# Masked attention over 8192 x 8192: TensorE tiles of 32 columns in place of 64 for the feature sums and the bin counts

### Which function is being tuned?

```python
def _L0_gnn_ref(item_embs, entity_embs, adj, W, a):
    Wh, We = item_embs @ W, entity_embs @ W              # 8192 x 64 each
    scores = (Wh @ a[:64, 0])[:, None] + (We @ a[64:, 0])[None, :]
    e = jnp.where(scores > 0, scores, 0.2 * scores)
    e = jnp.where(adj > 0, e, -9000000000000000.0)       # adj: 8192 x 8192 int32
    attention = jax.nn.softmax(e, axis=1)
    return jax.nn.elu(attention @ entity_embs + item_embs)

h = jnp.maximum(_layernorm(x, axis=-1), 0.0)
x = x + _L0_gnn_ref(h, entity_embs, adj, W, a)
```

### What was edited?

`count` and `sum_features` make each matmul of 64 stationary columns into two of 32, that write the same 128 partitions of `acc` and `counts` in four strips. Each strip streams the same 512 columns of its half. `sum_weights` had strips of 32 already. The matmuls of 128 columns (transposes, spreads) and `total` stay.

```diff
--- before.py
+++ after.py
@@ -18,6 +18,7 @@
 HALVES = N // BANK
 HT = NT // HALVES
 BINS = 64
+STRIP = 32
 SLOPE = 0.2
 EPS = 1e-5
 PARTS = 4
@@ -767,8 +768,10 @@
                 wait_coded(pe, c)
 
                 for h in range(HALVES):
-                    last = pe.matmul(counts[h * BINS:(h + 1) * BINS, :], ladder[:, c, :],
-                                     codes[:, c % CODE_SLOTS, h * BANK:(h + 1) * BANK], start=first, stop=last_one)
+                    for k in range(0, BINS, STRIP):
+                        last = pe.matmul(counts[h * BINS + k:h * BINS + k + STRIP, :], ladder[:, c, k:k + STRIP],
+                                         codes[:, c % CODE_SLOTS, h * BANK:(h + 1) * BANK],
+                                         start=first, stop=last_one)
                 if last_one:
                     last.then_inc(counted, 1)
 
@@ -807,9 +810,10 @@
                     elif b > 1:
                         pe.wait_ge(merged, b - 1)
                 for h in range(HALVES):
-                    last = pe.matmul(acc[b % 2][h * F:(h + 1) * F, :], ent[:, s, :],
-                                     weights[:, s % W_SLOTS, h * BANK:(h + 1) * BANK],
-                                     start=(s == FIRST[b]), stop=(s + 1 == FIRST[b + 1]))
+                    for k in range(0, F, STRIP):
+                        last = pe.matmul(acc[b % 2][h * F + k:h * F + k + STRIP, :], ent[:, s, k:k + STRIP],
+                                         weights[:, s % W_SLOTS, h * BANK:(h + 1) * BANK],
+                                         start=(s == FIRST[b]), stop=(s + 1 == FIRST[b + 1]))
                 if s + 1 == FIRST[b + 1]:
                     last.then_inc(features_summed, 1)
```

### Where does the old version spend its time?

One profiled execution on the slowest core, in us unless ns is written; L12 is line 12 of the kernel. 1 busy time (PEld: TensorE's weight loads), 2 busy tenths in 40 slices (PEclk: granted clock), 3 DMA queues, 4 the chain that ended last, 5 costly groups with the idle time before them and its releaser, 6 DMA issues.

```text
span 168.0 us, 3171 instructions; the slowest of 8 cores (165.1 to 168.0 us)
## 1 busy us (share of the span) xinstructions
PE 140.8 (84%) x866; PEld 45.1 (27%) x866; DVE 138.7 (83%) x201; ACT 122.5 (73%) x131; POOL 92.0 (55%) x80
## 2 busy tenths in 40 slices
PE   0499487669788969986999999999999979999950
PEld 0346232432222221321313322332222212223120
DVE  0699679375987999989999996999999699979264
ACT  3144364585899489889999979989997678986211
POOL 3019800070551583537999932789993697996200
PEclk9999858987999999999999999999999999999997
DMA  3999999999999998999999999993000000000001
GB/s 99 232 277 328 317 313 339 334 329 304 348 322 320 337 320 291 343 322 297 346 335 309 333 326 331 337 346 157 0 6 0 0 0 0 0 6 0 0 0 62
DMA packets 10320, 36.39 MB, mean 217 GB/s; under 512 B 1216, under 2 KB 1472, under 8 KB 10304
## 3 DMA queue, kind: packets, MB, share of 16 engines
q1 hardware_dynamic: 10224, 36.18, 66.2%
q10 hardware_dynamic: 80, 0.02, 0.1%
HBM read 35.93 MB, written 0.26 MB: 215 GB/s over the span
## 4 chain that ended last, share of the span: by engine, by line
PE 47%; DMA 20%; ACT 11%; DVE 9%; issue 8%; SPq 3%; DVEq 1%; ACTq 0%
PE acc L810 25%; DMA adj_slots<-adj 20%; PE dens L823 14%; PE spread L770 6%; ACT weights L393 4%; DVE weights L600 4%; ACT codes L360 4%; DVE codes L587 2%; SPq L279 1%; PE acc L837 1%; SPq L275 1%; ACT shift_rows L380 1%; PE dens L832 1%; ACT found L374 1%; DVE shift_diff L577 1%
## 5 line engine op out<-in xcount | busy, mean ns | idle before, releaser
L325 POOL TENSOR_TENSOR codes<-codes,shift_rows 128x512 int32<-128x512 int32 x55 | 76.0, 1405 | 47.1 <-ACT shift_rows L380 29.1
L600 DVE SCALAR_TENSOR_TENSOR weights<-u_rows,v_cols,codes 128x1024 f32<-128x1024 f32 x64 | 79.7, 1278 | 2.1 <-POOL codes L325 1.4
L393 ACT ACTIVATE weights<-weights,bias_cols 128x1024 f32<-128x1024 f32 x64 | 72.0, 1144 | 11.1 <-DVE weights L600 10.6
L810 PE MATMUL acc<-weights,ent_sb 128*64 128x512 f32 x256 | 65.4, 606 | 5.8 <-ACT weights L393 5.6
L360 ACT ACTIVATE codes<-adj_slots 128x1024 bf16<-128x1024 int32 x38 | 39.1, 1048 | 10.9 <-DMA adj_slots<-adj 10.9
L823 PE MATMUL dens<-weights,ones 128*32 128x512 f32 x256 | 34.1, 605 | 0.0
L810 PEld LDWEIGHTS acc<-weights,ent_sb 128*64 128x64 f32 x256 | 15.4, 135 | 39.5 <-issue 36.8
L770 PE MATMUL spread<-codes,ladder 128*64 128x512 bf16 x128 | 18.8, 387 | 3.4 <-ACT codes L360 2.8
L542 DVE TENSOR_SCALAR codes<-adj_slots 128x1024 bf16<-128x1024 int32 x26 | 18.7, 746 | 3.1 <-DMA adj_slots<-adj 3.1
L734 PE MATMUL acc<-ent_sb,ones 128*128 128x512 f32 x16 | 11.7, 895 | 1.9 <-DMA ent_sb<-ent 1.9
L770 PEld LDWEIGHTS spread<-codes,ladder 128*64 128x64 bf16 x128 | 6.7, 110 | 19.8 <-issue 17.3
(11 more groups left out here) (102 smaller groups left out, 84.5 us busy)
## 6 DMA issues: line engine op xcount, KB each, us to landing
adj_slots<-adj SPq DMA_DIRECT2D x64, 512.0 KB, 13.7
ent_sb<-ent SPq DMA_DIRECT2D x4, 512.0 KB, 8.6
xs<-x SPq DMA_DIRECT2D x1, 256.0 KB, 3.2
out<-result SPq DMA_DIRECT2D x2, 128.0 KB, 1.7
params_sb<-params ACTq DMA_DIRECT2D x1, 16.5 KB, 3.5
```

Source lines behind the costliest of these rows:

```text
L325: pool.tensor_tensor(slot, slot, shift_rows[:, b % 2, :].bitcast(I32), ALU.add).then_inc(masked_pool, 1)
L393: nc.scalar.activation(w, w, ACT.Exp, bias=bias_cols[:, s:s + 1]).then_inc(weights_ready, 1)
L600: dve.scalar_tensor_tensor(out=weights[:, s % W_SLOTS, :], in0=u_rows[:, :], scalar=v_cols[:, s:s + 1], in1=codes[:, s % CODE_SLOTS, :], o ...
L810: last = pe.matmul(acc[b % 2][h * F:(h + 1) * F, :], ent[:, s, :], weights[:, s % W_SLOTS, h * BANK:(h + 1) * BANK], start=(s == FIRST[b]) ...
```

### What were the times without the change?

| | |
|---|---|
| time, median of 3 runs | 169.02 us (168.94 to 169.81) |
| span of the profiled execution, slowest core (its own time; no other is recorded for it) | 168.0 us |
| spans of the 8 cores | 165.1 to 168.0 us |
| TensorE matmuls busy | 140.8 us (84%), 866 instructions |
| VectorE busy | 138.7 us (83%) |
| ScalarE busy | 122.5 us (73%) |
| GpSimd busy | 92.0 us (55%) |
| chain that ended last, by engine | PE 47%, DMA 20%, ACT 11%, DVE 9%, issue 8% |

### What was predicted before the run?

The prediction took TensorE to bound the kernel from 79.4 to about 130 us and from 137.3 us on; gains of 2.2 us at the end, 1.2 between and nothing earlier sum to 3.4 us, giving 165.6 us, range 163.4 to 169.2.

### What happened to the run time?

Faster: a run takes 1.0% less time than it did.

The changed kernel takes 167.04 us (median), the kernel before 168.94 us in the same comparison: a ratio of 0.9897, 95% interval 0.9864 to 0.9930, or 1.9 us by the medians. Some executions are slower by themselves, whatever the kernel; the ratio leaves them out, the medians do not. The time lies inside the range and on the forecast side; the forecast gain was 3.4 us.

The account below looks back on a forecast made before the run.

Parts of the forecast that it names:

- the forecast side: Whole kernel: faster by over 0.5%, chance 0.80; within 0.5% 0.09, slower by over 0.5% 0.11.
- The joints and their price: TensorE's feature and weight sums: each width change costs about 0.14 us; a pair of steps goes from 2.87 to 2.58 us.
- More matmuls and weight loads cost nothing: TensorE: the added matmuls and weight loads (256 and 128 trace rows become 512 and 256) were expected to hide.
- The prediction's way to a slower kernel: Counts cost as much as 0.1 us more each, feature sums 1.0 us a step: nothing closes, about 171 us.
- The end: 137.3 to 160.7 us: 16 width changes at 0.14 us give 2.2 us, allowed by VectorE's 4.9 us idle.
- The middle: 79.4 to 130 us: some 30 width changes would give 4 us; VectorE, idle only 1.8 us, limits it to 1.2 us.
- The sum: Whole kernel: the gains of all stretches together, 3.4 us.
- the earlier part: Before 79.4 us: the kernel waits for transfers and ScalarE, so nothing is gained.
- the prediction's remark that the transfers stop mattering at 79.4 us: From 79.4 us on: the DMA queue has stopped mattering and the chain of waits is almost wholly TensorE's.

### Why the time fell, and by less than forecast

**The main cause.** TensorE lost 0.12 to 0.15 us wherever the chains of waits show the width of its stationary tile change from one matmul to the next; such a place is called a joint here. The kernel before changed the width between the 64-column feature sums and the 32-column weight sums at every second step. With one width the unchanged weight sums went from 1.00 to 0.86 us and two steps of feature sums behind them from 1.87 to 1.72 us, and TensorE's busy time fell from 140.8 to 134.6 us. Of this the kernel got 1.9 us: the last feature sums end 2.1 in place of 3.2 us behind the last weights, and the middle of the kernel is about 1 us shorter. With the weight sums of the kernel before widened to 64 columns instead, so that all these sums have 64, the joints were gone as well (1.72 and 1.72 us), so the width is what counts, not the number of strips. The Trainium skill, TensorEngine Tiling (Array Packing), Key Properties, states that a change of the tiling mode, and not of the tile alone, drains TensorE. The traces agree, as far as they show it: 0.12 to 0.15 us at a change of width, and nothing between tiles of one width.

**The joints and their price: right.** The prediction read 0.14 us a joint from the chain of waits, 2.87 us for a pair of steps before and 2.58 us to come. The pieces after are 1.72 and 0.86 us, together 2.58 us.

**More matmuls and weight loads cost nothing: right.** Eight bf16 matmuls of 32 columns take the 0.43 us in which four of 64 ran, so one in every 53 ns is kept up, and one count matmul went only from 387 to 391 ns. The prediction's way to a slower kernel was that the counts would cost 0.1 us more each and a step of feature sums 1.0 us; neither came.

**The end: the joints right, what they bring there wrong.** The prediction took all 16 joints between 137.3 us and the end, 2.2 us, and took VectorE's idle time of 4.9 us there for the leave to do so. The end got 1.1 us. The step that failed is that idle time: 3.6 of the 4.9 us lie behind 155.1 us, where VectorE has next to nothing to make any more, as this window of the kernel before shows (its busy times: PE, PEld, DVE, ACT, POOL):

```profile
155.10:160.70 5.60, 5.58 (x32) 1.02 (x29) 2.05 (x4) 1.29 (x2) 1.04 (x1) 1.00 0.00 0
```

And the last weights came no sooner behind the first ones of their block. These are the Exps of the last 16 steps, with the starts of the first and the last: in the kernel before, in the changed kernel, and in the changed kernel with 27 of 64 steps of feature sums left out:

```profile
L393 ACT ACTIVATE weights<-weights,bias_cols x16: 1138/1152/1157, 133.9 to 156.3; 128x1024 f32<-128x1024 f32 x16
L394 ACT ACTIVATE weights<-weights,bias_cols x16: 1136/1150/1153, 133.1 to 155.6; 128x1024 f32<-128x1024 f32 x16
L394 ACT ACTIVATE weights<-weights,bias_cols x16: 1134/1149/1154, 131.1 to 153.5; 128x1024 f32<-128x1024 f32 x16
```

The stretch is 22.4 to 22.5 us in all three, on all eight cores of each: TensorE did not hold the making of these weights. What it can give back there is its own backlog, 3.2 us behind the last weights; with one weight sum and one feature sum left to do, 2.1 us is what stays, and 1.1 us is won. A run bears this out: strips of 32 in the last 16 steps' feature sums alone gave a ratio of 0.9926 (0.9898 to 0.9954), 1.2 us. And the 2.2 us are there where the others leave room: with GpSimd, VectorE and ScalarE masking, making and exponentiating only half of the columns, the same stretch went from 20.0 to 18.0 us by the change, and the backlog from 5.5 to 4.6 us.

**The middle: the size nearly right, its reason not shown.** The prediction counted 1.2 us of the 4 us of joints between 79.4 and 130 us, for VectorE had only 1.8 us of idle time there. The 30 steps ahead of the last 16 (from the start of their first Exp to that of the Exp behind them) took 54.5 to 54.7 us on seven cores of the kernel before and 56.0 on one; after the change they took 52.8 to 54.8 us, with a median of 53.5: about 1 us less. With the change everywhere but in the last 16 steps' feature sums the ratio was 0.9945 (0.9912 to 0.9979), 0.9 us. That something other than TensorE becomes the limit is right: with 27 of 64 steps of feature sums left out, these 30 steps still took 52.6 us (median; 52.1 to 53.7). But VectorE's idle time between 79.4 and 130 us was not used up, it went from 1.8 to 2.2 us, so that the 1.2 us came out so near is partly luck.

**The sum.** By these terms it should have been 1.1 or 1.2 at the end and 0.9 or 1.0 in the middle, about 2.1 us and not 3.4; the whole measured 1.9 us (1.2 to 2.3 by its interval). That the earlier part gives nothing holds as far as can be told: the Exp of step 18 (of 0 to 63), the first of these 30, starts at 75.0 to 79.4 us on the cores before, and at 75.5 to 79.1 us after.

**Where the rest of the joints' time went.** TensorE's busy time fell by 6.2 us and the kernel's by 1.9. The rest became waiting. On the slowest core of the changed kernel the chain of waits leaves the transfers at 76.9 us, is mostly TensorE's up to 110 us, and is led by VectorE and GpSimd from there on, where before it was TensorE's to the end but for 130 to 137 us. On four of the other cores the transfers are in the chain until 107 to 114 us, as these lines of two of them show; before, they had left it by 93 us on every core. So the prediction's remark that the transfers stop mattering at 79.4 us no longer held once TensorE was faster.

```profile
99.92 13.77 DMA adj_slots<-adj
```

```profile
91.65 15.03 DMA adj_slots<-adj
```

Three runs bear this out. With 23 us of feature sums left out of the changed kernel, its time stayed at 0.9890 of the kernel before (0.9852 to 0.9927), against 0.9897 for the change itself: for the kernel's time, TensorE hardly counts any more. With GpSimd, VectorE and ScalarE masking, making and exponentiating half of the columns in both kernels (two runs), the change brought 3.6 us (165.21 to 161.62) in place of 1.9, and the transfers now led until 115 us. How the loss divides among VectorE, its wait for GpSimd's masks and the transfers, in the full kernel, was not tried one by one.

### What carries over to other kernels?

Give matmuls that alternate the same tile width, if splitting one into narrower strips adds instructions only: a joint, a change of that width, was worth 0.12 to 0.15 us each way, and the split was free here. For what that brings at the end of a kernel, don't take the other engine's idle time in the last stretch; take the time between its last product and the end of the work that uses it, less what must follow that product anyway. For the middle, ask how much sooner the engine that makes the weights and the transfers can run at all: of 4 us of joints about 1 us came through. And compare the same step on all cores: where a step starts differs by 4 us between the cores of one execution, while the stretch of the last 16 steps' Exps repeats within 0.1 us.

### What did the runs show of the hardware?

A tile of 128 columns next to narrower ones makes the same joint: in the kernel before with its weight sums at 64 columns as well, two count matmuls take 0.34 us behind the 128-column transposes and 0.22 us elsewhere. And the price is seen in the instruction behind the change, whatever it is: the weight sums took 1.00 us behind a 64-column tile and 0.86 us behind one of their own width, with not a line of their code changed.
